# A transformer layer on eight cores: ternary weight tiles moved between the phases of the MLP

## The edit

The number of ternary tiles that stand in the order between the end of the attention part and the row blocks of each phase is 5, 21, 22, 20 instead of 11, 19, 19, 19. With the 4 tiles ahead of phase 0, and the 2 ahead of each of the first 12 evacuations, the total stays 96.

```diff
     for _c in range(4):
-        c_order += [("wq", next(_w)) for _ in range((11, 19, 19, 19)[_c])]
+        c_order += [("wq", next(_w)) for _ in range((5, 21, 22, 20)[_c])]
         if _c < 3:
             c_order.append(("tr", _c + 1))
         for _t in range(4 * _c, 4 * _c + 4):
             if _c < 3:
                 c_order += [("wq", next(_w)) for _ in range(2)]
             ...
             c_order.append(("evac", _t))
```

## The program it belongs to

```python
x = layernorm(x + attn(x))   # attn(): LN, QKV, RoPE, causal attention, x1 = x + out@Wo,
                             #   h = LN(x1); h = gelu(h @ W1) @ W2; returns x1 + h
x = layernorm(x + ffn(x))    # ffn(): down(silu(gate(x)) * up(x)), each a bitlinear:
def _weight_quant(w):        # the ternary weights; w is 4096 x 1024 or 1024 x 4096
    scale = 1.0 / clip(mean(abs(w)), 1e-05)
    return clip(round(w * scale), -1.0, 1.0) / scale
def _act_quant(x):           # rows of x to 8 bits
    scale = 127.0 / clip(max(abs(x), axis=-1), 1e-05)
    return clip(round(x * scale), -128.0, 127.0) / scale
```

## The kernel as it stood

| | before |
|---|---|
| time, median of 3 (range) | 1801.3 us (1800.69 to 1806.67) |
| profiled execution: its time, span of the slowest core (core 1) | 1800.24 us, 1798.7 us |
| spans of the 8 cores | 1781.4 to 1798.7 us |
| busy in the span: PE, DVE, ACT | 1654.0, 1048.2, 693.9 us |
| TensorE's waits for `c_xqc` (L1054), 590 to 1060 us | 19.7 us, 3 times, longest 17.3 |
| VectorE's idle time before L1022 (first pass of a tile) | 35.8 us, of it 19.5 for loads of `wgt` |
| granted clock 690 to 700, 700 to 710, 710 to 720 us | 0.64, 0.50, 0.84 |
| last tile's last pass starts | 1029.3 us |

### Its profile

How to read it: one execution, slowest core, us unless ns; L and a number is a source line. 1 busy time by engine, 2 the same in 40 slices (tenths; PEclk the granted TensorE clock), 3 DMA queues, 4 the chain that set the end, 5 groups by cost and what they waited for, 6 DMA issues and landing times.

```text
span 1798.7 us, 29956 instructions; the slowest of 8 cores (1781.4 to 1798.7 us)
## 1 busy us (share of the span) xinstructions
PE 1654.0 (92%) x10156; PEld 782.5 (44%) x10156; DVE 1048.2 (58%) x1702; ACT 693.9 (39%) x916; POOL 227.9 (13%) x339
## 2 busy tenths in 40 slices
PE   4788988888888996999999998999999999999997
PEld 2333433344444442444444443444444444444443
DVE  5657755666544666778878754444444444444443
ACT  3446756789999232340311302222222222222221
POOL 2000014322222111111222210000000000000000
PEclk9899989999999997999999999999999999999999
DMA  9759677554567589686685773000000000011000
GB/s 188 172 149 250 212 188 176 170 165 162 175 159 183 180 232 317 208 275 216 200 247 182 227 273 147 1 30 30 30 30 30 30 30 30 31 39 38 24 24 36
DMA packets 82166, 246.73 MB, mean 137 GB/s; under 512 B 10713, under 2 KB 27225, under 8 KB 79074
## 3 DMA queue, kind: packets, MB, share of 16 engines
q1 hardware_dynamic: 61874, 163.01, 29.5%
q0 software_dynamic: 14384, 58.73, 12.7%
q10 hardware_dynamic: 5760, 23.07, 3.8%
HBM read 216.44 MB, written 53.50 MB: 150 GB/s over the span
## 4 chain that ended last, share of the span: by engine, by line
PE 63%; DVE 14%; DMA 9%; issue 7%; ACT 5%; SPq 1%; DVEq 1%; POOL 0%; ACTq 0%; POOLq 0%
PE p_d L754 12%; PE p_g L741 12%; PE p_u L741 12%; PE p_h L648 7%; PE p_mlp L718 6%; ACT b_pt L1209 4%; PE p_ac L555 3%; PE p_st L528 3%; DMA c_wst<-wgt 3%; PE p_trd L434 2%; DMA scr_b<-a_bhml 2%; DVE a_tr L844 1%; DMA a_wst<-wgt 1%; PE p_mi L598 1%; PE p_hj L478 1%
## 5 line engine op out<-in xcount | busy, mean ns | idle before, releaser
L1209 ACT ACTIVATE b_pt<-p_st,a_bneg 128x1024 bf16<-128x1024 f32 (+1 forms) x288 | 286.2, 1072 | 48.6 <-PE p_st L528 46.0
L1085 DVE SCALAR_TENSOR_TENSOR d_h<-p_u,g_dcu,d_sg 128x512 f32<-128x512 f32 x128 | 95.9, 750 | 326.4 <-PE p_u L741 325.8
L741 PE MATMUL p_g<-d_wg,d_xqt 128*128 128x512 fp8e4 x1024 | 243.4, 381 | 5.7 <-DVE d_h L1085 4.4
L741 PE MATMUL p_u<-d_wu,d_xqt 128*128 128x512 fp8e4 x1024 | 242.1, 379 | 0.0
L754 PE MATMUL p_d<-d_wd,d_hqt 128*128 128x512 fp8e4 x1024 | 231.1, 379 | 0.9 <-ACT d_hqt L1267 0.9
L648 PE MATMUL p_h<-c_xn2t,c_w1b 128*128 128x512 bf16 x1024 | 225.6, 381 | 1.5 <-DVE g_wcol L1015 1.5
L718 PE MATMUL p_mlp<-c_w2b,c_h1t 128*128 128x512 bf16 x1024 | 226.1, 382 | 0.0
L1295 ACT ACTIVATE d_sg<-p_g,g_dcg 128x512 f32<-128x512 f32 x128 | 87.9, 687 | 315.0 <-PE p_g L741 314.9
L1241 ACT ACTIVATE c_h1t<-p_h,c_cols 128x512 bf16<-128x512 f32 x128 | 88.0, 687 | 287.1 <-PE p_h L648 282.9
L718 PEld LDWEIGHTS p_mlp<-c_w2b,c_h1t 128*128 128x128 bf16 x1024 | 100.8, 98 | 122.6 <-issue 3.6
L648 PEld LDWEIGHTS p_h<-c_xn2t,c_w1b 128*128 128x128 bf16 x1024 | 100.3, 98 | 122.2 <-issue 4.1
(11 more groups left out here) (146 smaller groups left out, 1666.4 us busy)
## 6 DMA issues: line engine op xcount, KB each, us to landing
a_wst<-wgt SPq DMA_DIRECT2D x32, 512.0 KB, 5.0
a_wst<-wut SPq DMA_DIRECT2D x32, 512.0 KB, 5.5
c_wst<-wgt SPq DMA_DIRECT2D x32, 512.0 KB, 7.0
c_wst<-wut SPq DMA_DIRECT2D x32, 512.0 KB, 5.2
c_wst<-wdt SPq DMA_DIRECT2D x32, 512.0 KB, 5.0
scr_w<-c_wq POOLq DMA_DIRECT2D x96, 128.0 KB, 5.2
c_wmc<-wdt ACTq DMA_DIRECT2D x20, 512.0 KB, 7.4
b_xt<-x SPq DMA_DIRECT2D x16, 512.0 KB, 4.7
```

The source lines that it names most:

```text
L741: mm = pe.matmul(p[n % 2][:], s_xqt[t % 2][:, k * 128:(k + 1) * 128], w8[:, k * INNER + oc * 512:k * INNER + (oc + 1) * 512], start=(k == ...
L1085: v.scalar_tensor_tensor(h[:, oc * 512:(oc + 1) * 512], p_u[n % 2][:], s_dcu[:, t:t + 1], s_sg[n % 2][:], ALU.mult, ALU.mult).then_inc(d_h, 1)
L1209: a.activation(s_pt[n % 4][:].rearrange("p (s q) -> p s q", s=2)[:, :, lo:512], p_st[n % 2][:].rearrange("p (s q) -> p s q", s=2)[:, :, lo ...
```

## On the chip

The kernel needs nearly the same time, 0.39% less.

The changed kernel takes 1793.97 us in the median against 1801.18 before: 0.9961 of the time, 95% interval 0.9943 to 0.9978, so 4 to 10 us less. Two of the six executions after ran in a slow state (1924 and 1954 us, one die at a lower clock), and the ratio compares only the fast ones, which after the change took 1791.8 to 1794.6 us. The profiled execution took 1791.8 us with a span of 1790.3; the cores' spans went from 1781.4 to 1798.7 us down to 1776.5 to 1790.3 us.

What follows compares the result with a forecast made beforehand. VectorE's fixed order of tiles and evacuations was taken to delay TensorE; 4.5 to 5 us at block 10 plus 2 to 6 us of load waits made about 9 us, hence 1792.5 us, 8 in 10 between 1785 and 1799.

Steps and rivals of the forecast that it cites:

- the first stall goes nearly whole: At row block 2: the 17.34 us stall for evacuation 0 goes nearly whole; about 19.6 us on offer with slower matmuls.
- much of it comes back at block 6, and the clock falls again: Evacuation 4 ends only about 10 us earlier, so TensorE, 20 us earlier, stalls anew near 803 us, clock lowered.
- 4.5 us of slack: At block 10: evacuation 8 ended at 935.38 us, block 10 started by 939.93 us, leaving 4.5 us.
- 2.3 us for a tile: Ahead of evacuation 8 only one tile is saved, worth 2.3 us of VectorE's time.
- 2 us for the clock: Some 2 us taken off the gain at block 10, for a lowered clock after the new stall.
- 2 to 6 us of VectorE's load waits: VectorE evacuates while loads are short, winning an estimated 2 to 6 of 19.5 us waited for wgt loads.
- about 9 us in sum: Total gain: 4.5 to 5 us at block 10 plus 2 to 6 us of VectorE's load waits.
- The strongest way to no gain: VectorE wins nothing, missing the loads again later, and two new stalls lower the clock; 2 to 3 us remain, 1799 us.

## Looking back

### Why the prediction came out nearly right

The forecast was 1792.5 us with a range of 1785 to 1799, faster; measured were 1793.97 us, 0.9961 of the time before (0.9943 to 0.9978).

**The cause of the gain.** VectorE handles tiles and evacuations in one order, and TensorE's row block 10 cannot start before evacuation 8 has freed its PSUM buffer. Counted from the first W2 matmul, evacuation 8 ended 5.4 us earlier (267.2 instead of 272.6, mean of eight cores): 2.3 us is the one tile fewer that stands ahead of it, and the rest is VectorE's shorter waits (for tile loads 2.1 us less, for the load of the rows of evacuation 1 1.9 less, for TensorE 0.8 more). The MLP became 5.1 us shorter (423.7 instead of 428.8). That it is evacuation 8 and not the stall at block 2 was shown by parts. With block 2 relieved but the six tiles put back in phase 1, the stall of 15 us merely moved to block 6 (17.4 us); evacuation 8 came 2.4 us earlier, by VectorE's waits alone, and the MLP took 426.3 us, 2.5 less than before. With the six tiles left in phase 0 and only the later phases as in the change, VectorE itself stood still 5.3 us for TensorE; evacuation 8 came 3.8 us later and the MLP took 432.3 us, 3.5 more. With two tiles more moved behind evacuation 8, it ended at 262.1 us where 262.4 had been forecast.

**Step: the first stall goes nearly whole.** Right. Block 2's wait was 15.1 us in the mean (17.34 on the core that was read) and is 0, and its 64 matmuls take 13.98 us instead of 15.85; evacuation 0 started 14.6 us after the first W2 matmul, the forecast was about 15.

**Step: much of it comes back at block 6, and the clock falls again.** Right. The forecast had TensorE stall anew near 141 us after the first W2 matmul (803 on that core's clock); it stalls from 140.8 us on, for 6.5 us. Evacuation 4 came 13.5 us earlier; the forecast was about 10 us, apart from load waits.

**Step: block 10 gains 4.5 us of slack plus 2.3 us for a tile, less 2 us for the clock, plus 2 to 6 us of VectorE's load waits; about 9 us in sum.** The terms hold in kind, the sum was too large. Block 10 starts 8.9 us earlier: 5.4 from evacuation 8 and 3.5 of slack used up (block 10 started 3.6 us after evacuation 8, now 0.1). VectorE's waits gave some 3 us, at the low end of what was forecast; those for loads of `wgt` alone, which the forecast named, fell by only 1.8 us in the mean. The 2 us for the clock stood at the wrong place: they were meant for the new stall at block 6, but what was lost there only shortened the wait of 4.9 us at block 10. The charge fell due at block 10 itself: its stall was followed by 64 matmuls of 14.88 to 16.55 us instead of 13.98, 2.3 us went back, and block 12 starts 6.6 us earlier. That is what remains of the 9 us at this point.

**What was missed: the wait for the feed-forward's first rows.** TensorE now reaches their transposes before the load has landed, 1.1 us in the mean and up to 2.33, and together with slower matmuls after it that turns 6.6 into 5.1 us. In SyncE's program that load stands behind another that waits for the rows of block 13 to be stored (9.79 us on the slowest core). The prediction has no term for it. With two more tiles moved from phase 2 to phase 3, evacuation 8 came another 5.1 us earlier and block 12 started 6.6 us earlier than with the change, but this wait grew to 6.2 us and the MLP stayed at 424.2 us.

**The strongest way to no gain** (VectorE wins nothing and two new stalls lower the clock) came half true: there were two new stalls, both with a lower clock, but VectorE did win some 3 us.

**What the tiles cost.** VectorE makes three passes over a tile. Without one of them, the clamp to -1, 0, 1, on tiles 17 to 95 the stalls at blocks 6 and 10 sank to 0.9 and 0 us and the kernel took 0.986 of the time before (0.9829 to 0.9891). So the passes over the tiles are work that holds TensorE up, though about half of what was saved went into longer waits for tile loads (45.5 us instead of 21.9 up to evacuation 8). A pass over 128 x 1024 f32 takes 694 to 752 ns in the mean, where the sum of two such tiles in SBUF (L941) takes 1218. The Trainium skill, in "VectorE: DVE Perf Modes" (the perf-mode tier table), gives an f32 `tensor_scalar` in SBUF a doubled rate and `tensor_tensor` the plain one; the trace agrees as far as those durations go, a factor of 1.6 to 1.8.

**Open, and luck.** Against the forecast sum of about 9 us, the MLP gained 5.1, while the ratio of the whole kernel stands for some 7 us. So a part of the nearness of 1793.97 to 1792.5 us is luck. In the two profiled runs the mean span of the eight cores fell by 6.8 us: 5.1 in the MLP, and 1.8 because the cores started the MLP earlier (652.9 instead of 654.7 us in the mean), where the order is still the same; the feed-forward behind it took as long as before, to 0.1 us. In the other four kernels that start lay between 653.8 and 655.6. I put it down to the spread of runs; it was not tested. The interval of the ratio, 4 to 10 us, contains 5.1.

### What to carry to other kernels

Where one engine serves another through a fixed order of two kinds of work, moving work out of the way of the first wait only moves the wait: compare, at each later point where the other engine needs something, how much work stands ahead of it before and after, and the last of these points that binds gives the gain. Take the waits of the serving engine into that sum as well: it can run out of work when the other engine is late, as here for 5.3 us when only the later phases were changed. And look one bound further down: here a load that stood behind another one's wait for a store already cost 1.1 us, and 6.2 when two more tiles were moved out of the way.

### What was not expected of the hardware

A stall of TensorE of 3 to 7 us cost as much afterwards as one of 17. After 17.34 us (before), 7.47 and 3.25 us (after) the next 64 matmuls took 16.27, 15.91 and 16.44 us instead of 13.98, at granted clocks of 0.50 to 0.84 around the first and of 0.73 to 0.80 in the windows around the others. So two stalls of 11 us in sum cost about twice the clock loss of one of 17. Not every wait did: the waits of 0.5 to 2.45 us before the change were followed by 64 matmuls of at most 13.97 us, and so was one of 3.41 us in the kernel with phase 0 as before. The Trainium skill, in "TensorE: Matmul & The Clock Gate" (Part 1), gives the clock gate two states, 1.2 and 2.4 GHz. The rows agree as far as they go: 0.50 from 700 to 710 us before, 1.00 from 815 to 824 us after; a value between, as 0.76 for 806 to 815 us, is the mean of a window that holds both (0.50 up to 810 us, 1.00 from 811 on).

Loads were slow where the feed-forward's weights came in. In the stretch from 1035 to 1075 us the loads of `d_xq` took 9.2 us to land with the change and 10.8 with two more tiles in phase 3, at DMA shares of 1.01 and 1.00 from 1040 to 1060 us; before the change, issued later, they took 5.1, and without the clamp, where the last tile came some 24 us earlier, 4.7.
